# Row statistics inside the two mixtures, routing in chunks of 8, 8, 16, 16, 16 tiles, one exponential per mixture

## The diff under test

- `stage_row_stats` ahead of both mixtures is dropped; its chain of small operations runs inside the mixture on VectorE, for chunk 0, for chunks 1 and 2, and for the rest (`statistics`), with the square roots on ScalarE (`deviations`). In the second mixture the per-tile moments (`bn_stats`) move there too, out of `add_features`.
- The routing chunks are 8, 8, 16, 16, 16 tiles. `prefix(0)` now comes right behind chunk 0, the others one chunk late as before.
- Softmax weights: one exponential for all tokens after routing, and `weigh` behind the slots.
- The weight pieces are split at chunks 1 and 2 (before: at 1 and 3).
- In the graph stage's map, VectorE makes the low parts, not GpSimd; in the LSTM's first length, GpSimd makes them, not VectorE.

```diff
+    SIZES = [8, 8] + [16] * (TILES // 16 - 1)
+    CHUNKS = len(SIZES)
+    STATISTICS = [(0, 1), (1, 3), (3, CHUNKS)]
+    ROUNDS = 2 if affine else 1
...
@@ tensor @@
             for n in range(CHUNKS + 1):
                 if n < CHUNKS:
-                    for g in range(n * PER, (n + 1) * PER):
+                    for g in groups(n):
                         transposes(g)
                         logits(g)
-                if n:
+                if n == 0:
+                    prefix(0)
+                elif n > 1:
                     prefix(n - 1)
@@ scalar @@
+            def deviations(i):
+                begins, ending = STATISTICS[i]
+                cols = slice(STARTS[begins], STARTS[ending])
+                for n in range(ROUNDS):
+                    act.wait_ge(s["spread"], i * ROUNDS + n + 1)
+                    act.activation(sd[:, cols], v2[:, cols], ACT.Sqrt).then_inc(s["deviation"], 1)
...
             for n in range(CHUNKS + 1):
+                for i, (begins, _) in enumerate(STATISTICS):
+                    if begins == n:
+                        deviations(i)
                 if n < CHUNKS:
-                    for g in range(n * PER, (n + 1) * PER):
+                    for g in groups(n):
...
-                if n:
-                    act.wait_ge(s["gap_ready"], n)
-                    act.activation(ex[:, :], gap[:, :], ACT.Exp).then_inc(s["exp_done"], 1)
-                if n in (1, 3):
-                    split_hi(n - 1)
-                    split_hi(n)
+                if n in (1, 2):
+                    split_hi(2 * n - 2)
+                    split_hi(2 * n - 1)
+            act.wait_ge(s["gap_ready"], CHUNKS)
+            act.activation(ex[:, :], gap[:, :], ACT.Exp).then_inc(s["exp_done"], 1)
@@ vector @@
+            def statistics(i):
+                begins, ending = STATISTICS[i]
+                cols = slice(STARTS[begins], STARTS[ending])
+                if not affine:
+                    for t in range(STARTS[begins], STARTS[ending]):
+                        last = tile_stats(dve, c, t)
+                    step(last)
...
+                root(dve.tensor_scalar(v2[:, cols], var[:, cols], EPS, None, ALU.add))
+                step(dve.reciprocal(c.rstd[:, cols], sd[:, cols]))
...
-            for g in range(PER):
-                normalise(g)
+            def begin_chunk(n):
+                for i, (begins, _) in enumerate(STATISTICS):
+                    if begins == n:
+                        statistics(i)
+                for g in groups(n):
+                    normalise(g)
+
+            begin_chunk(0)
             for n in range(CHUNKS):
-                if n + 1 < CHUNKS:
-                    for g in range((n + 1) * PER, (n + 2) * PER):
-                        normalise(g)
+                if 0 < n < CHUNKS - 1:
+                    begin_chunk(n + 1)
                 choose(n)
                 position(n)
-                weigh(n)
-                for part, (chunks, _, _) in enumerate(PARTS):
-                    if chunks == n + 1:
+                if n == 0:
+                    begin_chunk(1)
+                for part, (tiles, _, _) in enumerate(PARTS):
+                    if tiles == STARTS[n + 1]:
                         list_slots(part)
-                if n in (1, 3):
-                    split_lo(n - 1)
-                    split_lo(n)
+                if n in (1, 2):
+                    split_lo(2 * n - 2)
+                    split_lo(2 * n - 1)
@@ add_features, vector @@
-                if wanted(1):
-                    dve.wait_ge(s["x_out"], done(g - 1))
-                    group_stats(dve, c, g - 1)
@@ stage_lstm, gpsimd @@
+            for n in range(SHARES[2]):
+                split_share(2, n)
+            for i in range(3 * B // 2):
+                for t in plan[1, i][0]:
+                    z, n = q[t.par], width(t)
+                    pool.wait_ge(z["hi_ready"], t.splits + 1)
+                    pool.tensor_tensor(goal(h[1], t), as_goal(state[t.par][:, 0:n], t), goal(h[0], t).bitcast(F32), ALU.subtract).then_inc(z["lo_ready"], 1)
@@ stage_graph_conv: the low parts of the map, gpsimd -> vector @@
+                        if wanted(3):
+                            dve.wait_ge(s["hi_ready"], done(g - 3))
+                            at = half_graph(g - 3, was)
+                            dve.tensor_tensor(flat[1][:, at], y[was][:, :], flat[0][:, at].bitcast(F32), ALU.subtract).then_inc(s["lo_ready"], 1)
```

More of the change, by code:

```diff
@@ L567, in _ @@
                     dve.sem_inc(s["y_ready"], 2)
+                    dve.sem_inc(s["lo_ready"], 2)
                     dve.wait_ge(s["maps_in"], len(loads) * 16)
@@ L570, in _, with half_graph @@
                         dve.memset(v[:, 1:B + 1, N:SLOT].bitcast(F32), 0.0)
+                    def half_graph(g, par):
+                        return ds((g - par) * (SLOT // 2) + SLOT + par * GN, GN)
+                    flat = [v[:, :, :].rearrange("p b n -> p (b n)") for v in y0]
                     def body(g, par, wanted):
@@ L580, in body @@
                                               bg[0][:, :].unsqueeze(1).broadcast_to([P, GT, P]), ALU.add).then_inc(s["y_ready"], 1)
[L582 to L591, removed]
+                        if wanted(3):
+                            dve.wait_ge(s["hi_ready"], done(g - 3))
+                            at = half_graph(g - 3, was)
+                            dve.tensor_tensor(flat[1][:, at], y[was][:, :], flat[0][:, at].bitcast(F32), ALU.subtract).then_inc(s["lo_ready"], 1)
+                    rounds(dve, GROUPS, 3, body)
                 @block.scalar
@@ L635, in stage_graph_conv @@
         recycle_semaphores(nc)
-        with taking_statistics(c, "gc"):
-            add_features(c, f)
-            stage_row_stats(c, "norm3", False)
+        add_features(c, f)
 def map_constants(c, ctx):
@@ L814, in body @@
                     dve.tensor_tensor(xt, ps[:, par, :], xt, ALU.add).then_inc(s["x_out"], 1)
-                if wanted(1):
-                    dve.wait_ge(s["x_out"], done(g - 1))
-                    group_stats(dve, c, g - 1)
-            rounds(dve, c.GROUPS, 1, body)
+            rounds(dve, c.GROUPS, 0, body)
         @block.tensor
@@ L986, in split_share @@
                 pool.tensor_tensor(w_lo[w][:, cols], raw[w][:, cols], w_hi[w][:, cols].bitcast(F32), ALU.subtract).then_inc(s["next_lo"], 1)
-            for p in range(2, MAX_WINDOW + 1):
+            for n in range(SHARES[2]):
[5 more added lines that the diff above has]
+                    pool.tensor_tensor(goal(h[1], t), as_goal(state[t.par][:, 0:n], t), goal(h[0], t).bitcast(F32), ALU.subtract).then_inc(z["lo_ready"], 1)
+            for p in range(3, MAX_WINDOW + 1):
                 for n in range(SHARES[p]):
@@ L1054, in emit @@
                     return
+                if t.p <= 2 and t.splits:
+                    dve.wait_ge(z["lo_ready"], t.splits)
                 dve.tensor_tensor(state[par][:, 0:n], gate[GATE_O][par][:, 0:n], tc[par][:, 0:n], ALU.mult).then_inc(z["state_ready"], 1)
@@ L1061, in emit @@
                 dve.tensor_copy(hi, made).then_inc(z["hi_ready"], 1)
-                dve.wait_ge(z["hi_ready"], t.splits + 1)
-                dve.tensor_tensor(lo, made, hi.bitcast(F32), ALU.subtract).then_inc(z["lo_ready"], 1)
+                if t.p > 1:
+                    dve.wait_ge(z["hi_ready"], t.splits + 1)
+                    dve.tensor_tensor(lo, made, hi.bitcast(F32), ALU.subtract).then_inc(z["lo_ready"], 1)
             walk(dve, advance, emit)
@@ L1132, in stage_mixture @@
     HC = H // P
-    CT = 8
-    CHUNKS = TILES // CT
-    PER = CT // GT
+    SIZES = [8, 8] + [16] * (TILES // 16 - 1)
+    CHUNKS = len(SIZES)
+    STARTS = [sum(SIZES[:n]) for n in range(CHUNKS + 1)]
+    CT = max(SIZES)
+    chunk_of = [next(n for n in range(CHUNKS) if t < STARTS[n + 1]) for t in range(TILES)]
     FULL = d.REGION // SLOT_ROWS
@@ L1139, in stage_mixture, with sure, groups @@
     L = f"L{d.layer}ex"
[L1141 to L1146, removed]
+    def sure(tiles):
+        return -(-(2 * tiles * P - E * (SLOT_ROWS - 1)) // SLOT_ROWS)
+    PARTS = [(32, 0, sure(32)), (48, sure(32), sure(48)), (TILES, sure(48), SLOTS)]
+    SENT_FIRST = 48
     part_of_slot = [next(i for i, (_, _, end) in enumerate(PARTS) if j < end) for j in range(SLOTS)]
-    part_of_tile = [next(i for i, (chunks, _, _) in enumerate(PARTS) if t < chunks * CT) for t in range(TILES)]
+    part_of_tile = [next(i for i, (tiles, _, _) in enumerate(PARTS) if t < tiles) for t in range(TILES)]
+    STATISTICS = [(0, 1), (1, 3), (3, CHUNKS)]
+    ROUNDS = 2 if affine else 1
     MOST = max(end - first for _, first, end in PARTS)
+    def groups(n):
+        return range(STARTS[n] // GT, STARTS[n + 1] // GT)
     with ExitStack() as ctx:
@@ L1163, in stage_mixture, with of_tiles, of_experts @@
         rank = sb("rank", [P, CT, E])
-        again = sb("again", [P, E, CT])
```

(136 more changed lines are left out.)

## The program it belongs to

```
x = x + graph_attention(_layernorm(x), adj, ...)
x = x + mixture_0(_layernorm(x), ...)     # 8 experts, 2 per row, hidden 256, gelu
x = x + graph_conv_and_lstm(_layernorm(x), adj, ...)   # window lengths 1, 2, 3, 4
x = x + mixture_1(_layernorm(x), ...)     # 8 experts, 2 per row, hidden 512, relu

# a mixture, cut:
scores = einsum('bsd,de->bse', xn, Wr) + br
top, idx = top_k(scores, 2);  w = softmax(top)
for e in range(E):
    h = act(einsum('bsd,dh->bsh', xn, W1[e]) + b1[e])
    y = y + (einsum('bsh,hd->bsd', h, W2[e]) + b2[e]) * w_full[..., e, None]
```

## The kernel as it stood

| | |
|---|---|
| time, median of 3 runs | 1773.24 us (1771.11 to 1776.96) |
| the profiled execution: its time, its span | 1774.06 us, 1772.3 us |
| busy: PE, DVE, ACT, POOL | 73%, 63%, 51%, 47% |
| mean granted TensorE clock | 0.863 |

### One profiled run, no edit

The page is one execution under the profiler, slowest core; times in us unless marked ns, Lnnn a source line. Parts: engine busy times, 40 slices in busy tenths (PEclk is TensorE's granted clock), DMA queues, the critical chain, the costliest instruction groups (busy, mean ns, idle before and its releaser), DMA issues. The chain is left out here.

```text
span 1772.3 us, 24867 instructions
## 1 busy us (share of the span) xinstructions
PE 1295.6 (73%) x7424; PEld 1136.5 (64%) x7424; DVE 1119.2 (63%) x2935; ACT 907.1 (51%) x1551; POOL 829.7 (47%) x834
## 2 busy tenths in 40 slices
PE   2699994346756620589899669989955349999967
PEld 2699994335545520468788558889944248888847
DVE  6688875664646628633311497778776567777744
ACT  2699882115656624322222576666622117777746
POOL 0498862777777774210000010122005777777761
PEclk9799995558989975799999899999965559999988
DMA  5799501544656626011010699900013546878837
GB/s 194 169 252 248 124 2 37 168 129 133 192 155 195 195 69 194 30 36 36 24 53 19 147 249 248 194 1 1 1 45 120 202 173 212 258 253 258 254 123 271
DMA packets 243796, 250.96 MB, mean 142 GB/s; under 512 B 18400, under 2 KB 213728, under 8 KB 238048
## 3 DMA queue, kind: packets, MB, share of 16 engines
q1 hardware_dynamic: 224224, 207.59, 44.7%
q0 software_dynamic: 19456, 41.98, 6.6%
HBM read 125.18 MB, written 124.34 MB: 141 GB/s over the span
## 5 line engine op out<-in xcount | busy, mean ns | idle before, releaser
L1337 POOL DMA_INDIRECT rows_out<-L1ex_back,L1ex_to x156 | 158.3, 1015 | 50.8 <-issue 47.7
L1337 POOL DMA_INDIRECT rows_out<-L0ex_back,L0ex_to x156 | 155.6, 997 | 47.6 <-issue 46.1
L984 POOL CAST ls_w_hi<-ls_raw 128x256 fp32r<-128x256 f32 (+1 forms) x10 | 6.4, 636 | 351.0 <-DMA ls_raw<-in_WhhT 232.3
L402 POOL TENSOR_TENSOR att_e<-att_e,att_q 128x1024 f32<-128x1024 f32 x64 | 150.6, 2373 | 32.1 <-ACT att_e L460 32.1
L1330 POOL DMA_INDIRECT rows_in<-L1ex_made,L1ex_pos x128 | 131.0, 1023 | 57.1 <-issue 38.7
L1330 POOL DMA_INDIRECT rows_in<-L0ex_made,L0ex_pos x128 | 125.9, 984 | 58.1 <-issue 38.7
L1509 ACT ACTIVATE L1ex_u<-L1ex_ps,L1ex_wt 128x512 f32<-128x512 f32 x156 | 107.4, 689 | 59.0 <-PE L1ex_ps L1413 51.7
L1413 PE MATMUL L1ex_ps<-L1ex_x_hi,L1ex_wt 128*128 128x512 f32 x312 | 130.8, 421 | 4.6 <-DVE L1ex_x_lo L1668 3.7
L1084 PE MATMUL ls_ps<-gc_y_hi,ls_w_hi 128*128 128x344 f32 (+2 forms) x334 | 112.0, 335 | 28.6 <-ACT ls_go L1017 19.9
L1676 DVE TENSOR_TENSOR L1ex_u_lo<-L1ex_u,L1ex_u_hi 128x512 fp32r<-128x512 f32 x156 | 108.4, 695 | 35.5 <-ACT L1ex_u_hi L1511 30.1
L510 PE MATMUL att_ps<-att_Wh,att_pT 128*128 128x129 f32 x1024 | 126.6, 277 | 2.7 <-ACT att_pT L479 2.7
(11 more groups left out here) (343 smaller groups left out, 3955.4 us busy)
## 6 DMA issues: line engine op xcount, KB each, us to landing
rows_in<-unused_row SPq DMA_DIRECT2D x16, 4224.0 KB, 40.2
L1ex_wt<-split_weights SPq DMA_DIRECT2D x39, 1028.0 KB, 6.8
L0ex_wt<-split_weights SPq DMA_DIRECT2D x39, 516.0 KB
L0ex_rows<-rows_in SPq DMA_DIRECT2D x39, 264.0 KB, 3.0
L1ex_rows<-rows_in SPq DMA_DIRECT2D x39, 264.0 KB, 3.6
L0ex_made<-rows_out SPq DMA_DIRECT2D x16, 512.0 KB, 7.8
gc_adj<-in_adjT SPq DMA_DIRECT2D x16, 512.0 KB, 3.8
split_weights<-L1ex_wt SPq DMA_DIRECT2D x8, 1024.0 KB, 7.7
```

What stands on the lines that cost most here:

```text
L402: pool.tensor_tensor(e[i % NE][:, :], e[i % NE][:, :], q[i % NQ][:, :], ALU.add).then_inc(s["e_ready"], 1)
L984: pool.tensor_copy(w_hi[w][:, cols], raw[w][:, cols]).then_inc(s["next_hi"], 1)
L1337: pool.indirect_dma_start(d.made[:, :], bass.IndirectOffsetOnAxis(to[j % NY][:, k:k + 1], 0), back[:, j % NY, k * P:(k + 1) * P], None).th ...
```

## Measured

The kernel now needs 2.3% more time.

The changed kernel takes 1815.8 us (1814.1 to 1817.2, four runs); the kernel before, on the same chip, 1775.1 us (1771.1 to 1777.6). The ratio is 1.0231, with a 95% interval of 1.0207 to 1.0255: about 41 us slower. The profiled execution took 1817.2 us, with a span of 1815.5 us.

What follows compares the result with a forecast made beforehand. GpSimd was taken to bound both mixtures; stalls less earlier starts, 40 - 10 us in the second and 29 - 5 in the first, made some 54 us slower, with 4 back in LSTM and map: 1823 us, between 1792 and 1842.

Steps and rivals of the forecast that it cites:

- What bounds the mixtures: Both mixtures: GpSimd's 284 indirect DMAs, 1.26 us apart, set the pace; one 8-tile chunk feeds it for 20 us.
- The wait for chunk 1: Chunk 1's offsets stand behind chunk 2's four groups: 33 us against 20, GpSimd stalls 13 us (9 in the first mixture).
- The wait for chunk 2: Chunk 2's offsets come 50 us after chunk 1: GpSimd stalls about 27 us in the second mixture, 20 in the first.
- less traffic: Second mixture, wait for chunk 2: the stall of about 27 us was taken with less traffic.
- need that root: Four groups of chunk 3, ahead of chunk 2's offsets, need ScalarE's square root, taken behind the split of pieces 2 and 3.
- The earlier starts: GpSimd starts sending earlier: 10 us gained in the second mixture, 5 in the first.
- The LSTM and the map: LSTM and graph stage's map: only 4 us taken back, as the LSTM's first length stays with ScalarE.
- The sum: Whole kernel: 40 - 10 in the second mixture, 29 - 5 in the first, some 54 us slower; 1823 us predicted.
- The other side: Both mixtures: GpSimd is never starved, only earlier starts remain, about 1756 us; faster by over 0.3% got 0.08.

## Review

### Why the prediction was right, and where one of its steps was not

The changed kernel is 41 us slower (ratio 1.0231, interval 1.0207 to 1.0255), and the main cause is that GpSimd, which issues its scatters back to back through both mixtures, now runs out of placed tiles: it waits 66.4 us for the second and third chunk of tiles (chunks 1 and 2) of the two mixtures, which it did not before. This is shown, not only argued: with TensorE's offsets put right behind their own chunk and ScalarE's square roots ahead of the weight split, and all else as changed, the waits fall to 5.0 us and the kernel takes 1754.7 us, 1.7% less than before the change (ratio 0.9832, interval 0.9791 to 0.9872).

- **What bounds the mixtures.** The prediction had GpSimd's 284 indirect DMAs, 1.26 us apart, set the pace, so that any hole in them reaches the end. In the first mixture new waits of 28.3 us against a start 6.1 us earlier put the last scatter back 22.9 us later. In the second, waits of 38.2 us and a start 8.0 us later make 46.2, and the last scatter was 43.0 us late: nearly one to one.
- **The wait for chunk 1.** It was put down to offsets that stand behind the four groups of chunk 2, at 13 and 9 us. It measured 11.2 and 8.0. With TensorE's offsets moved right behind their own chunk and nothing else changed it was 0.7 and 0.
- **The wait for chunk 2.** Forecast at 27 and 20 us, it measured 27.0 and 20.3; the forecast of 50 us from chunk 1 to chunk 2 measured 49.6. The 27 is in part luck: 50 less the 20 us that chunk 1 was to feed GpSimd would be 30, and 3 were taken off for less traffic. The traffic saved nothing (piece 3 was split 28.7 us after VectorE finished piece 0, and 28.5 before the change); the 3 us came from GpSimd, whose 16 sends of chunk 1 took 22.6 us. The path forecast, from the square root behind the weight split through four groups of chunk 3 to the offsets, is the one that the trace shows, but one step of it was incomplete: it said that these groups "need that root", as if the root alone held them. With the square roots alone moved ahead of the split the wait only fell to 24.8 and 15.3 us, and the kernel was still 1.7% slower than before the change (1814.7 us). Chunk 3's copies out of PSUM stand behind the same casts of weight pieces 2 and 3, which wait for their DMAs; in the changed kernel the first of them starts 3.0 us after the root (1417.0 against 1414.0), and with the root moved it still starts right behind the casts. There is a second path that the prediction did not name: VectorE waits for the root ahead of choosing experts for chunk 2 itself, so moving the offsets alone still leaves waits of 22.5 and 11.2 us (VectorE then waits 20.7 us for the root in the second mixture). Only both moves together free chunk 2 (1.9 and 2.3 us). ScalarE runs its program in order in these rows: a root whose input was ready at 1395.2 waits for casts that have no data. The Trainium skill, TensorE: Matmul & The Clock Gate, section "Architectural detail: the array is 16× 32×32, not 1× 128×128", says that "ACT/DVE are strict FIFO"; the trace agrees, with 18.8 us between variance and root.
- **The earlier starts.** 10 us were taken for the second mixture and 5 for the first; they were 11.9 and 6.1.
- **The LSTM and the map.** 4 us were taken for both. 3.3 us came back between the first normalising of the graph stage and the LSTM's start, none in the LSTM: its first work stands 19.9 us later than before and its last 19.8.
- **The sum.** It was 50 us (1823) where 40.7 were measured. The waits were 2.6 us less than forecast (66.4 for 69), the earlier starts gave 3.0 us more, and the last scatter of the second mixture was 3.2 us less late than its start and waits add up to. These differences are between two profiled executions, whose spans differ by 43.2 us, 2.5 more than the medians.
- **The other side.** The strongest way to a faster kernel was said to be one in which GpSimd never starves, at 1756 us, 17 us less than before. The change as it is did not do this, but the kernel with both orders changed comes close to that case: GpSimd waits 5.0 us, and it took 1754.7 us. That the two times agree is partly luck, because the kernel before took 1786.2 us beside it, not 1773. It is 31.5 us faster by the medians and 19.8 by the fastest executions (1772.4 and 1752.6), while the gains read from the traces above (6.1, 3.3 and 11.9 us), less the 5.0 us of waits, make 16.3. That it is faster is shown; by how much stays open. So the rest of the change, taken together, is a gain, and the order of the work around it gave it back; no run takes the statistics, the one exponential or the moved low parts back alone.
- **The clock.** It is no rival explanation. TensorE's granted clock while the first chunks are routed was 0.50, its level of 1.2 GHz, before the change (299 to 365 and 1327 to 1420 us), with it (293 to 362 and 1336 to 1433 us) and with both orders changed (295 to 362 and 1326 to 1400 us).
- **The chunk sizes.** With eight chunks of 8 tiles and all else as changed the waits were 35.7 us and the time 1788.8 us, no difference from the kernel before, measured beside it (ratio 1.0034, interval 0.9987 to 1.0081). A 16-tile chunk puts four groups of 3.5 us ahead of an offset instead of two: each of the four waits fell by 7.2 to 8.4 us, together about half of the loss. The weight pieces 2 and 3 are split 8 tiles earlier in that kernel, and what this does alone was not measured.

### What to carry to other kernels

Where one engine issues work back to back, count how long each batch feeds it, and then how long every other engine's program order takes to deliver the next batch: here a batch of 20 us, followed by the next only 31 or 50 us later, made holes of 66.4 us in all, and the earlier starts of 18 us did not pay them back. Bigger batches behind a software pipeline that lags by one batch made the deliveries later (66.4 us of waits, 35.7 with the small batches), and a job that waits for a DMA (here the weight casts) must not stand in an in-order queue ahead of work on that chain. When two paths end within a few microseconds of each other, removing either alone shows little of what both are worth (the 27.0 us wait fell to 22.5 or to 24.8 us by one, to 1.9 by both), so test them alone and together.

### What the runs showed of the hardware that had not been expected

Issuing an indirect DMA is not of constant cost. Beside VectorE's split of a weight piece (two operations of 2.2 us, both inputs in SBUF) the first send of chunk 1 took 2.75 us instead of 0.96, starting 0.4 us after the first of them. The two engines in the changed kernel's timeline:

```profile
1383.16 4.49 DVE L1725 TENSOR_TENSOR L1ex_wt<-L1ex_back,L1ex_wt 128x2048 fp32r<-128x2048 f32 x2
1383.53 2.75 POOL L1357 DMA_INDIRECT rows_in<-L1ex_made,L1ex_pos  x1 [11.16 <-DVE L1ex_pos L1690]
1386.58 1.90 POOL L1357 DMA_INDIRECT rows_in<-L1ex_made,L1ex_pos  x1 [0.30 <-issue]
```

In the first mixture's slots, with TensorE's offsets moved right behind their own chunk, one scatter in four took 1.48 us over a long stretch, and it started beside a 512-column subtraction on VectorE: of the 22 scatters that started within 0.05 us behind such a subtraction, 21 took 1.48 us. In the kernel with both orders changed only 2 of 16 did, and the others took 0.95 or 0.96. Offsets moved alone:

```profile
583.43 0.69 DVE L1756 TENSOR_TENSOR L0ex_u_lo<-L0ex_u,L0ex_u_hi 128x512 fp32r<-128x512 f32 x1
583.47 1.48 POOL L1364 DMA_INDIRECT rows_out<-L0ex_back,L0ex_to  x1 [0.30 <-issue]
```

Both orders changed:

```profile
581.38 0.77 DVE L1757 TENSOR_TENSOR L0ex_u_lo<-L0ex_u,L0ex_u_hi 128x512 fp32r<-128x512 f32 x1
581.43 0.96 POOL L1364 DMA_INDIRECT rows_out<-L0ex_back,L0ex_to  x1 [0.30 <-issue]
```

The 156 scatters of the first mixture cost 163.7 us with the offsets moved alone (163.1 with the square roots moved alone) against 155.3 with both, 8.4 us in executions whose code differs only in the routing. That may be part of why the kernel before ranged over 19 us beside these runs; no run isolated it. The Trainium skill, SBUF — State Buffer, section "Who interferes with whom", says that a VectorE instruction with two SBUF inputs contends with a GpSimd instruction that reads SBUF. The trace agrees as far as the 2.75 us go; the second pair, where GpSimd starts 50 ns after VectorE and is not held up (the subtraction took 0.77 us instead of 0.69), shows that overlap alone does not tell.
